# VectorE's mixture weights and first-choice sums in the last group of heads: one block behind the last q/m item, or one piece behind each item

**Trace summary.** The page is one execution under the profiler, slowest core; times in us unless marked ns, Lnnn a source line. Parts: engine busy times, 40 slices in busy tenths (PEclk is TensorE's granted clock), DMA queues, the critical chain, the costliest instruction groups (busy, mean ns, idle before and its releaser), DMA issues. The chain is left out here.

```text
span 1022.0 us, 22104 instructions
## 1 busy us (share of the span) xinstructions
PE 907.5 (89%) x7874; PEld 392.7 (38%) x7874; DVE 847.0 (83%) x1096; ACT 728.5 (71%) x1542; POOL 462.9 (45%) x588
## 2 busy tenths in 40 slices
PE   2888446999999999999999899999999999999888
PEld 1554311332432334344434444344434333322257
DVE  6999789899899878886889688877888799894846
ACT  3556200788788878787888788778878788789822
POOL 4677568565201253344833474354132245355610
PEclk8999755999999999999999999999999999999979
DMA  9766810301200324244413542255334321112113
GB/s 324 267 248 248 276 46 11 105 3 38 68 2 2 115 78 121 76 133 147 125 53 98 151 143 74 72 162 132 77 85 125 90 62 49 32 58 64 37 52 124
DMA packets 82084, 106.65 MB, mean 104 GB/s; under 512 B 10000, under 2 KB 59064, under 8 KB 80952
## 3 DMA queue, kind: packets, MB, share of 16 engines
q1 hardware_dynamic: 74488, 85.83, 26.1%
q0 software_dynamic: 6528, 17.83, 6.8%
q10 hardware_dynamic: 960, 1.57, 0.5%
HBM read 67.37 MB, written 37.50 MB: 103 GB/s over the span
## 5 line engine op out<-in xcount | busy, mean ns | idle before, releaser
L1275 DVE TENSOR_REDUCE blk<-psP 128x2 f32<-128x1024 f32 (+2 forms) x576 | 641.4, 1162 | 103.5 <-PE psP L1421 53.7
L1221 ACT ACTIVATE probs<-psS 128x512 f32<-128x512 f32 (+3 forms) x1280 | 589.2, 541 | 162.2 <-PE psS L1458 153.1
L1458 PE MATMUL psS<-Qs,Ks 50*128 50x512 f16 (+3 forms) x1280 | 332.0, 353 | 24.5 <-ACT probs L1221 15.4
L1418 PE MATMUL psP<-Ks,Qs 48*128 48x512 f16 (+3 forms) x1280 | 299.6, 363 | 31.7 <-DVE blk L1275 20.5
L1514 PE MATMUL psO<-probs,Vs 128*32 128x512 f32 (+3 forms) x2560 | 300.3, 547 | 6.0 <-POOL probs L1124 4.9
L1124 POOL TENSOR_SCALAR_AFFINE_SELECT probs<-probs 128x512 f32<-128x512 f32 x128 | 88.1, 689 | 356.3 <-ACT probs L1221 317.4
L1458 PEld LDWEIGHTS psS<-Qs,Ks 50*128 50x128 f16 x1280 | 96.4, 93 | 256.6 <-ACT probs L1221 149.2
L1418 PEld LDWEIGHTS psP<-Ks,Qs 48*128 48x128 f16 x1280 | 80.4, 94 | 132.9 <-DVE blk L1275 94.8
L1421 PE MATMUL psP<-later,eye 64*128 64x128 bf16 x1024 | 103.6, 223 | 0.0
L1514 PEld LDWEIGHTS psO<-probs,Vs 128*32 128x32 f32 x2560 | 52.9, 108 | 86.4 <-issue 65.2
L1421 PEld LDWEIGHTS psP<-later,eye 64*128 64x128 bf16 x1024 | 78.1, 98 | 19.6 <-issue 1.7
(11 more groups left out here) (170 smaller groups left out, 729.3 us busy)
## 6 DMA issues: line engine op xcount, KB each, us to landing
xn<-we_scratch SPq DMA_DIRECT2D x72, 256.0 KB
expert_scratch<-xn SPq DMA_DIRECT2D x36, 256.0 KB
v_scratch<-vst SPq DMA_DIRECT2D x8, 1024.0 KB, 4.0
qk_scratch<-part SPq DMA_DIRECT2D x32, 256.0 KB, 4.0
Vs<-v_scratch SPq DMA_DIRECT2D x16, 512.0 KB, 3.9
Qs<-qk_scratch SPq DMA_DIRECT2D x168, 32.0 KB
Ks<-qk_scratch SPq DMA_DIRECT2D x168, 32.0 KB
acc<-x SPq DMA_DIRECT2D x8, 512.0 KB, 9.2
```

The source lines that it names most:

```text
L1221: nc.scalar.activation(probs[u % NPR][:, h, q0:CH], psS[:, k % SB, q0:CH], ACT.Exp, scale=exp_scale).then_inc(s_read[k % SB], 1)
L1275: nc.vector.tensor_reduce(out, src, AX.X, ALU.max).then_inc(item_ok[slot], 1)
L1418: ins = pe.matmul(psP[:, slot, at:at + w], Qs[r][rows, qt // CT, p, t * P:(t + 1) * P], Ks[r][rows, kc, p, 0:w], start=True, stop=True)
L1458: pe.matmul(psS[:, k % SB, q0:CH], Ks[r][rows, kt // CT, p, kt % CT * P:(kt % CT + 1) * P], Qs[r][rows, c, p, q0:CH], start=True, stop=Tru ...
```

**Old kernel.**

| what | value |
|---|---|
| device time, median of 3 (lowest, highest) | 999.36 us (999.1, 1001.29) |
| span of the profiled execution | 1022.0 us |
| PE, DVE, ACT, POOL busy | 89%, 83%, 71%, 45% |
| granted clock of TensorE over the span | 0.957 |
| `output`, from its first matmul to the end | 981.1 to about 1018.7 us |
| adds of the first choices, L1369 | 32, 13.5 us in all |
| TensorE's wait for a mask in the last group, L1514 on L1124 | 4.3 us, once |

**Computes.**

```python
xn = _layernorm(x)
x = x + attention(xn, Wqkv, Wout, bout) + mixture(xn, gate_w, gate_b, expert_w, expert_b)
# attention: B=2, N=2048, D=256, 16 heads of 16, rotary Q and K, causal softmax
# mixture:
gate_probs = softmax(xn @ gate_w.T + gate_b)               # 8 experts and 2 null ones
weights, selected = top_k(gate_probs, 2)
norm_w = weights * (selected < 8) / their sum               # the mixture's weights
out[token] = norm_w[first] * y[first] + norm_w[second] * y[second]   # y = xn @ expert_w + expert_b
```

**Modification.** In the last group the mixture's weights (15 small operations) stand behind item 0, and the sums of the first choices behind items 1 to 32, one 128x256 tile behind each; before, all of them stood behind the last q or m item.

```diff
--- before.py
+++ after.py
@@ -1361,19 +1361,18 @@
                 step(nc.vector.tensor_scalar(wsel[:, :, :], wsel[:, :, :], unscale[:, 0:1], None, ALU.mult))
                 stepped()
 
-            def add_first():
-
-                dve.wait_ge(y_in[0], 16 * TILES)
-                dve.wait_ge(bout_ok, ONE + TILES)
-                for t in range(TILES):
-                    nc.vector.scalar_tensor_tensor(out=acc[:, t, :], in0=xn[:, t, :], scalar=wsel[:, 0, t:t + 1],
-                                                   in1=acc[:, t, :], op0=ALU.mult, op1=ALU.add).then_inc(added, 1)
+            def add_first(t):
+
+                if t == 0:
+                    dve.wait_ge(y_in[0], 16 * TILES)
+                    dve.wait_ge(bout_ok, ONE + TILES)
+                nc.vector.scalar_tensor_tensor(out=acc[:, t, :], in0=xn[:, t, :], scalar=wsel[:, 0, t:t + 1],
+                                               in1=acc[:, t, :], op0=ALU.mult, op1=ALU.add).then_inc(added, 1)
 
             for g in range(GROUPS):
                 j, r = divmod(g, 2)
                 kind = KIND[g]
                 items = lists[kind]
-                rest = max(n for n, x in enumerate(items) if x[0] in "qm")
                 for n, item in enumerate(items):
                     slot = slot_of(n)
                     dve.wait_ge(item_ps[slot], ONE + HALVES * (uses(g, n) + 1))
@@ -1400,9 +1399,10 @@
                         turned(slot, M_TURN[item[1:]])
                     else:
                         normalise(j, r, WALK.index(item[2]), item[2], slot)
-                    if kind == "last" and n == rest:
+                    if kind == "last" and n == 0:
                         weights()
-                        add_first()
+                    elif kind == "last" and n <= TILES:
+                        add_first(n - 1)
 
         @block.tensor
         def _(pe):
```

**Outcome.** The kernel now needs 1.4% more time.

The kernel after takes 1014.07 us (median of 4, 1013.03 to 1014.34), the one before 999.25 us (median of 4): ratio 1.0144, 95% interval 1.0128 to 1.016. The change makes it 14.8 us slower.

What follows compares the result with a forecast made beforehand. It took VectorE, with TensorE at most two items ahead, to leave little room between items 0 and 25: 999.4 + 13 late - 7.25 back at the end + 1 for the clock = about 1006 us, between 996 and 1012.

Steps and rivals of the forecast that it cites:

- The items run about 13 us late: Last group, items 0 to 25: of 17 us of weights and adds some 4 fit VectorE's free time; 13 us lost.
- Behind 921 us both are too busy to make up for it: Last group after item 25: TensorE and ScalarE cannot recover the delay of about 13 us.
- The later 7 adds cost nothing: Last group after item 25: the last 7 of 32 adds fit into VectorE's free time, at no cost.
- Stopping TensorE behind item 0 may lower the clock, for 1 us: Start of the last group: TensorE stopped for 5 us may run at a lower clock, costing some 1 us.
- 4.25 us back, and about 3 us for matmuls that no longer run at the lower clock: End of the last group: without the block of adds the GpSimd mask is short, ending TensorE's stand and the low clock.
- The rival of 995 us: Last group: TensorE paces VectorE's reduces, pieces slip into gaps, 3 us show, 7 to 8 come back; faster had chance 0.22.

Runs made afterwards that it cites:

- The kernel with the mask of 6.95 us: Against the kernel after, weights kept behind item 0 but the 32 adds put in one block behind item 39; 1012.55 us, ratio 1.0114 to the kernel before.

**Why the prediction was wrong.**

The prediction was 1006 us, between 996 and 1012; measured were 1014.07 us. The direction held, the size did not.

The main cause of the loss, first. Between items 0 and 25 of the last group VectorE was busy 27.3 of 30 us before the change and TensorE 29.3, and TensorE can run only two items ahead of VectorE. The change puts the 15 small operations of the weights (6.2 us) and 25 of the 32 adds there; between two of VectorE's reduces of score blocks an add takes 0.39 us. The traced stretch grows from 29.79 to 43.60 us, by 13.8 us, and VectorE is busy 42.4 us of it. With the weights alone moved there it grew by 6.3 us, with the adds alone by 7.4 us, and with all pieces moved behind item 25 it was 29.79 us again.

The two prices have different causes. The adds fill VectorE: with them alone it was busy 36.9 of 37.4 us. The weights stop TensorE, 5.3 us in one piece, and it had 0.7 us of 30 free; with them alone VectorE had more time free than before (3.3 us).

The rest of the sum. The two kernels' traces at their usual times are 13.5 us apart (spans of 1011.2 and 997.7 us): 13.8 us in this stretch, 2.0 us less behind it, and 1.7 us ahead of the last group, where both run the same instructions. All traces but the first one of the kernel before differ by up to 1.8 us there, for a cause that was not found. The timed medians, 999.25 and 1014.07 us, are 14.8 us apart; the traced execution after the change is the shortest of its four, 1013.03 us.

- **"The items run about 13 us late"**, from 17 us of new work and 4 us of free time: right in size, 13.8 us measured. VectorE's work grew by 15.1 us, as an add took 0.39 us and not 0.42, and the free time shrank by only 1.3 us. The stretch had 2.7 us free, not 4; the first profile had 3.7 of 31. The reading that VectorE is busy 8.5 to 8.7 us of every 10 left out ten microseconds with 9.1.
- **"Behind 921 us both are too busy to make up for it"**: right. From item 25 to the last maxima the kernel takes 30.01 us before and 29.88 us after.
- **"The later 7 adds cost nothing"**: borne out by the same two figures. With the adds alone that part took 31.03 us, at a clock of 0.94; why is open.
- **"Stopping TensorE behind item 0 may lower the clock, for 1 us"**: the stop came, 5.3 us, and the clock was 0.56 in the ten microseconds that follow, so mostly at 1.2 GHz, the lower of its two levels (1.00 is 2.4 GHz). With the weights alone moved TensorE's matmuls in the stretch were busy 1.1 us longer at a clock of 0.91, and 3.1 us longer at 0.87 in another execution without the adds. In the kernel after this price cannot be told from the rest, as VectorE is busy nearly throughout.
- **"4.25 us back, and about 3 us for matmuls that no longer run at the lower clock"**: this is the step that failed. It took a stand of TensorE behind a mask of 7.19 us for a part of every execution, when the executions that were timed here did not show it. In a second profile of the kernel before, which took 999.47 us, the masks inside the adds were 0.68 to 0.85 us, and from the last maxima to the output stage it took 24.8 us, not 30.6. With weights and adds left out altogether the kernel took 998.1 us (ratio 0.9988, 0.9974 to 1.0002), so no 7 us lay there. What came back in the trace is 1.9 us: 0.66 us up to the output stage and 1.25 us in it (40.62 against 41.87 us, at a clock of 0.96 against 0.91).
- **The rival of 995 us**, that most pieces slip into gaps that TensorE leaves and only 3 us of the weights show: wrong, by the 6.3 us of the weights alone and the 7.4 us of the adds alone.

With 1.9 us in place of 7.25 the prediction's sum is 999.4 + 13 - 1.9 + 1 = 1011.5 us. Of the 2.6 us that are left to 1014.07 us the traces put 1.7 us ahead of the last group, and the traced execution after the change lies 1.0 us under the median. So neither belongs to a term of the sum.

The warning was in the profile. The profiled execution of the kernel before spanned 1022.0 us, 23 us over the timed 999.36 us. The text ahead of the prediction put that down to the profiler's scale, but the kernel after spans 1011.2 us at a time of 1013.03 us and the second profile of before 997.7 us at 999.47 us: there a span is 1.8 us under the time of its own execution. So the first profile was of an execution some 24 us longer than those timed. Of these, 18.8 us lie ahead of the last group (its item 0 began at 889.99 us, in the second profile at 871.21) and 5.5 us from there to the end, where the long mask is. Single long rows in such a profile needed a second witness.

How the long mask comes about is shown in part. In two executions (masks of 7.19 and 6.95 us) it began while adds with both inputs in the on-chip memory ran back to back, and it ended half a microsecond after the last of them. The Trainium skill, SBUF — State Buffer, section "SBUF: two separate sides", says that VectorE and GpSimd share one pair of ports; an operation of VectorE with two such inputs takes it exclusively against a GpSimd operation that reads there, and whichever starts first has it for the whole instruction. The short masks of 0.67 to 0.89 us inside the same blocks, against 0.64 us elsewhere, and single adds of 0.88 us beside a mask, against 0.47 us, agree with one operation waiting for one. The long ones go further than that: they outlast some 15 adds of under 0.5 us each. What decides between 0.8 and 7 us was not found; the same block had short masks ahead of the long one in both executions.

How often the mask hits the kernel before is not settled either. On another chip one of its executions took 999.7 us and 18 took 1003.98 us or more, more than 4 us longer. That they had the long mask is a guess, and the kernel after was not run there.

**What to carry to other kernels.**

Work that is off the critical path is placed by the free time in that stretch, of its engine and of the engine that paces it, not by how finely it is cut. Here 25 adds of 0.39 us in a full stretch cost 7.4 us, and 6.2 us of small operations in one piece cost as much as they are long, since TensorE was busy 98% there and could not make up for its stand. The same operations and all 32 adds as one block in a stretch where VectorE had little else to do cost 1.9 us in the traces and 1.5 us in the times, in executions without a long mask.

Before a gain is booked from one long row, compare the span of the profiled execution with the timed runs; where they differ by more than the spread of the times, take the row for an accident until a second trace shows it. And a long unbroken run of VectorE operations beside short GpSimd operations that TensorE waits for cost some 7 us in some executions here and nothing of the kind in others.

**What was not expected of the hardware.**

- A GpSimd mask of 0.64 us took 6.95 and 7.19 us inside a block of VectorE adds in two traced executions, and under 0.9 us in a third one with the same block. The kernel with the mask of 6.95 us took 1005.69 us in one execution and 1012.5 to 1012.8 us in three.
- The kernel before took 999.56 us in the median of twelve executions on one chip (a thirteenth took 2033.92 us, for a reason not known) and 1005.13 us on another. Its profiled parts up to the last group do not explain this: two other kernels, which are the same up to there, reach item 0 at 871.10 and 872.02 us on the slower chip, against 871.21 us for the kernel before on the faster one.
- The output stage took 39.2 us where TensorE's clock was at 1.00 throughout and 41.9 us where it was at 0.91 in the mean, with the same instructions.
